# Key weights by chunks, the decay matrix in one run per partition, and the order of roots, low parts and copies around the group norm

**Profiler page.** One profiled execution on the slowest core, in us unless ns is written; L12 is line 12 of the kernel. 1 busy time (PEld: TensorE's weight loads), 2 busy tenths in 40 slices (PEclk: granted clock), 3 DMA queues, 4 the chain that ended last, 5 costly groups with the idle time before them and its releaser, 6 DMA issues.

```text
span 182.5 us, 3088 instructions; the slowest of 8 cores (175.9 to 182.5 us)
## 1 busy us (share of the span) xinstructions
PE 164.1 (90%) x1122; PEld 134.0 (73%) x1122; DVE 110.8 (61%) x236; ACT 113.9 (62%) x199; POOL 63.8 (35%) x72
## 2 busy tenths in 40 slices
PE   7499999999886991939999999999999999989991
PEld 7499999778786971827777997888886665547660
DVE  1389789994316735246426167977784493798841
ACT  4477762930648654039831899977959267789920
POOL 2846006343052554400002167549234152129200
PEclk9999999999999999796999999999999999999998
DMA  6899999898999999999992296599999200300003
GB/s 138 207 288 325 305 302 289 281 153 199 323 327 340 290 164 191 285 356 211 211 320 106 60 261 240 187 243 306 305 298 308 83 2 5 113 0 4 0 0 100
DMA packets 13167, 37.08 MB, mean 203 GB/s; under 512 B 2008, under 2 KB 4192, under 8 KB 13152
## 3 DMA queue, kind: packets, MB, share of 16 engines
q1 hardware_dynamic: 13120, 36.88, 72.5%
q10 hardware_dynamic: 32, 0.00, 0.0%
HBM read 34.08 MB, written 0.47 MB: 189 GB/s over the span
## 4 chain that ended last, share of the span: by engine, by line
PE 70%; DMA 18%; ACT 6%; DVE 2%; issue 1%; SPq 1%; DVEq 0%
DMA w_raw<-in_w_split 18%; PE psum L71 11%; PE psum L73 11%; PE psum L72 11%; PE psum L1354 6%; PE psum L1341 5%; PE psum L1298 4%; PE psum L1379 4%; PE psum L1320 4%; PE psum L1464 3%; PE psum L1324 3%; PE psum L1445 2%; ACT w_q L676 2%; ACT w_hi L622 2%; ACT h_g L762 1%
## 5 line engine op out<-in xcount | busy, mean ns | idle before, releaser
L622 ACT ACTIVATE w_hi<-w_raw 128x1024 fp32r<-128x1024 f32 (+2 forms) x19 | 19.3, 1024 | 29.0 <-DMA w_raw<-in_w_split 29.0
L812 DVE TENSOR_TENSOR w_lo<-w_raw,w_hi 128x1024 fp32r<-128x1024 f32 (+1 forms) x15 | 19.8, 1320 | 19.4 <-ACT w_hi L622 19.4
L947 DVE TENSOR_REDUCE small<-psum 112x1 f32<-112x750 f32 x16 | 14.9, 938 | 7.6 <-PE psum L1324 7.6
L560 POOL TENSOR_SCALAR f_raw<-f_raw,wq_inv 128x1024 f32<-128x1024 f32 x12 | 13.5, 1136 | 15.3 <-DMA f_raw<-in_w_ffn 10.0
L71 PE MATMUL psum<-xt_hi,w_hi 128*128 128x224 f32 x64 | 17.8, 278 | 1.2 <-ACT gate L651 1.2
L73 PE MATMUL psum<-xt_hi,w_lo 128*128 128x224 f32 x64 | 17.6, 275 | 0.0
L72 PE MATMUL psum<-xt_lo,w_hi 128*128 128x224 f32 x64 | 17.6, 275 | 0.0
L672 ACT ACTIVATE f_raw<-f_raw 128x1024 f32<-128x1024 f32 x16 | 16.8, 1048 | 0.0
L717 ACT ACTIVATE prob<-psum,small 112x750 f32<-112x750 f32 x16 | 14.2, 886 | 3.8 <-DVE small L947 3.5
L520 POOL TENSOR_TENSOR w_lo<-w_raw,w_hi 128x1024 fp32r<-128x1024 f32 (+1 forms) x4 | 8.4, 2112 | 15.2 <-ACT w_hi L622 15.2
L676 ACT ACTIVATE w_q<-f_raw,magic 128x1024 bf16<-128x1024 f32 x12 | 13.6, 1147 | 0.0
(11 more groups left out here) (175 smaller groups left out, 422.5 us busy)
## 6 DMA issues: line engine op xcount, KB each, us to landing
f_raw<-in_w_ffn SPq DMA_DIRECT2D x28, 512.0 KB, 11.5
w_raw<-in_w_split SPq DMA_DIRECT2D x19, 512.0 KB, 10.0
w_raw<-in_w_ffn SPq DMA_DIRECT2D x4, 512.0 KB, 11.0
tab<-in_xpos SPq DMA_DIRECT2D x2, 896.0 KB, 11.3
k_o<-k_e SPq DMA_DIRECT2D x8, 187.5 KB, 12.0
wq_f<-in_w_split SPq DMA_DIRECT2D x2, 512.0 KB, 18.1
dmat<-pw_scr SPq DMA_DIRECT2D x1, 784.0 KB, 12.0
k_e<-k_e SPq DMA_DIRECT2D x4, 187.5 KB, 8.4
```

Of the source, the lines that this page charges most:

```text
L560: pool.tensor_scalar(piece, piece, wq_inv[:, i // NF:i // NF + 1], MAGIC, ALU.mult, ALU.add).then_inc(wf_round_pool, 1)
L622: act.activation(flat(w_hi, n), flat(w_raw, n), ACT.Copy).then_inc(w_hi_done, 1)
L812: dve.tensor_tensor(flat(w_lo, n), flat(w_raw, n), raw(flat(w_hi, n)), ALU.subtract).then_inc(w_lo_dve, 1)
L947: dve.tensor_reduce(negmax[:, t, h:h + 1], score_row(u), AX.X, ALU.max, negate=True).then_inc(max_done, 1)
```

**Starting point.**

| | before |
|---|---|
| median of 3 runs | 185.85 us (183.32 to 197.71) |
| profiled execution: its own time | 184.32 us |
| span of the slowest core in it | 182.5 us (cores 175.9 to 182.5) |
| TensorE (PE) busy | 164.1 us, 90% |
| ScalarE (ACT), VectorE (DVE), GpSimd (POOL) busy | 113.9, 110.8, 63.8 us |
| granted TensorE clock, 66 to 82 us | 0.89 |
| granted TensorE clock, 82 to 90 us | 0.79 |
| granted TensorE clock, 90 to 145 us | 1.00 |
| DMA share, 8 to 90 us | 0.98 to 1.04 |
| DMA share, 90 to 107 us | 0.58 |
| chain that ended last: PE, DMA, ACT | 70%, 18%, 6% |

**Reference program.**

```python
def retention(hidden_states, w_qkv, w_gated, w_proj, decay):   # L = 224, 8 heads
    ...
    q, k = _xpos(q, k)
    expo = idx[:, None] - idx[None, :]
    dm = jnp.where(causal[None], decay[:, None, None] ** jnp.where(causal, expo, 0).astype(jnp.float32)[None], 0.0)
    retention = jnp.einsum('bhtd,bhsd->bhts', q, k) * scale * dm[None]
    out = jnp.einsum('bhts,bhsv->bhtv', retention, v)
    x = out.transpose(0, 2, 1, 3).reshape(Bsz, L, NH, HD_V)
    mu = x.mean(-1, keepdims=True)
    var = ((x - mu) ** 2).mean(-1, keepdims=True)
    normed = ((x - mu) / jnp.sqrt(var + EPS)).reshape(Bsz, L, VD)
    gate = jax.nn.silu(hidden_states @ w_gated.T)
    return gate * normed @ w_proj.T

def cross(x, context, Wq, Wk, Wv, Wo, bo):                     # context (750, 384)
    q, k, v = x @ Wq, context @ Wk, context @ Wv
    attn = jax.nn.softmax(jnp.einsum('bihd,bjhd->bhij', q, k) * SCALE, axis=-1)
    ...

def feed_forward(h):                                           # 512 -> 2048 -> 512
    # weight_quant: wq = clip(round(w / mean(|w|)), -1, 1); act_quant: rows rounded to 8 bits
    ...

x = x + retention(_layernorm(x), ...)
x = x + cross(_layernorm(x), ctx_768, ...)
x = x + feed_forward(_layernorm(x), ...)
```

**Modification.** The decay matrix is stored in SBUF with the rows' own pitch, T + TT values per head, so that one run of DROW values per partition covers all heads; the last head's run is T long. The slices of `s_decay` follow that pitch, and the region grows by 1,600 bytes per partition. Both key pieces are loaded, copied and subtracted in three chunks of 256 columns, each chunk of the first behind its context chunk, and TensorE waits by chunk. GpSimd computes the group-norm roots ahead of the low parts of pieces 17 and 18, one behind each group. The orders of ScalarE and VectorE change in the mixed stage: copies of results stand ahead of weight copies, and VectorE's low parts of pieces 14, 16 and 19 stand later. In the last stage the order of signs and of row maxima changes, and `keep_clock` issues 2 matmuls where it issued 8. Two semaphores are merged into others.

```diff
@@ -31,6 +31,7 @@
 HID = 2048
 HC = HID // 128
 EPS = 1e-5
+DROW = (H - 1) * (T + TT) + T
 MAGIC = 12582912.0
 QK_SCALE = DK ** -0.5
 NBIT = 8
@@ -55,12 +56,12 @@
 F_HOME = (SLOTS - 2, SLOTS - 1, 0, 1)
 F_ROUND = [F_SLOT[:n].count(slot) for n, slot in enumerate(F_SLOT)]
 F_BEFORE = [max([m for m in range(n) if F_SLOT[m] == F_SLOT[n]], default=None) for n in range(4 * NF)]
-Q_ORDER = (0, 1, 2, 3, 4, 5, 6, 7, 8, 9, 11, 12, 13, 14, 10, 15)
+Q_ORDER = tuple(range(16))
 Q_ON_POOL = (0, 1, 2, 3, 4, 5, 11, 12, 6, 7, 13, 14, 8, 9, 10, 15)
 assert sorted(Q_ON_POOL) == sorted(Q_ORDER)
 LO_ON_POOL = (13, 15, 17, 18)
 PT_SLOTS, PROB_SLOTS = 4, 3
-SPLIT = [n for n, p in enumerate(PIECES) if p[0] not in ("wq", "wo") and n != 1]
+SPLIT = [n for n, p in enumerate(PIECES) if p[0] not in ("wk", "wq", "wo")]
 
 
 def raw(ap):
@@ -154,13 +155,13 @@
         tab, qk_raw, qk_sin, qk_cos = (rv[n] for n in ("tab", "qk_raw", "qk_sin", "qk_cos"))
 
 
-        ra = region(37632,
+        ra = region(39232,
                     [("xn", [TT, NT, D], F32)],
                     [("pad_h", [128, 17664 // 4], F32), ("h_g", [TT, NT, HID], F32)],
                     [("pad_s", [128, 4 * (T + TT)], F32), ("nrm", [TT, 2, H, DV], F32)],
                     [("s_f", [TT, 4, T + TT], F32),
                      ("xt_hi", [128, KC, T], F32R), ("xt_lo", [128, KC, T], F32R), ("pad_nrm", [128, 256], F32),
-                     ("qk_f", [128, 2, KC, T], F32), ("v_f", [TT, 2, 1024], F32), ("dmat", [TT, H, T], F32)],
+                     ("qk_f", [128, 2, KC, T], F32), ("v_f", [TT, 2, 1024], F32), ("dmat", [TT, DROW], F32)],
                     [("pad_q", [128, (37120 - 2 * 4096) // 4], F32), ("wq_f", [128, 2, PIECE], F32)],
                     [("xn2", [TT, NT, D], F32), ("yt", [128, KC, T], F32)],
                     [("o_f", [128, KC, T], F32), ("cn", [TT, 2, D], F32), ("cr", [TT, 2, D], F32), ("xq_t", [128, KC, T], BF16),
@@ -205,10 +206,10 @@
         c_in = [sem(f"c_in{n}") for n in range(2 * CC)]
         w_in = [sem(f"w_in{s}") for s in range(SLOTS + 2)]
         W_LANDED = [16 * (ROUND[n] + 1) for n in range(len(PIECES))]
-        k_in = [sem("k_in0"), sem("k_in1"), w_in[SLOT[1]]]
+        k_in = [[sem(f"k_in{n}{c}") for c in range(CC - 1)] + [w_in[SLOT[n]]] for n in range(2)]
         f_in = [sem(f"f_in{s}") for s in range(FSLOTS + len(F_HOME))]
-        (init, held_dve, held_pool, w_hi_done, w_lo_dve, d_pow, d_step, d_scr, d_in) = (sem(n) for n in (
-            "init", "held_dve", "held_pool", "w_hi_done", "w_lo_dve", "d_pow", "d_step", "d_scr", "d_in"))
+        (init, held_dve, held_pool, w_hi_done, w_lo_dve, d_step, d_scr, d_in) = (sem(n) for n in (
+            "init", "held_dve", "held_pool", "w_hi_done", "w_lo_dve", "d_step", "d_scr", "d_in"))
         (ln_stats, ln_var, root_in, ln_rstd, xn_done, xt_full, xt_hi_done, xt_lo_done) = (sem(n) for n in (
             "ln_stats", "ln_var", "root_in", "ln_rstd", "xn_done", "xt_full", "xt_hi_done", "xt_lo_done"))
         (c_hi_done, c_lo_done, k_full, k_hi_done, k_lo_done, k_turn, k_dup, bv_full, bv_done) = (sem(n) for n in (
@@ -273,17 +274,17 @@
         def lo_made(n):
 
             made = [m for m in SPLIT if m <= n and (m in LO_ON_POOL) == (n in LO_ON_POOL)]
-            return (w_lo_pool, len(made)) if n in LO_ON_POOL else (w_lo_dve, len(made) + (CC if n > 1 else 0))
+            return (w_lo_pool, len(made)) if n in LO_ON_POOL else (w_lo_dve, len(made) + 2 * CC)
 
         def hi_made(n):
 
-            return w_hi_done, SPLIT.index(n) + 1 + (CC if n > 1 else 0)
-
-        def k_hi_made(c):
-            return w_hi_done, 2 + c
-
-        def k_lo_made(c):
-            return w_lo_dve, 2 + c
+            return w_hi_done, SPLIT.index(n) + 1 + 2 * CC
+
+        def k_hi_made(n, c):
+            return w_hi_done, n * CC + c + 1
+
+        def k_lo_made(n, c):
+            return w_lo_dve, n * CC + c + 1
 
         def last_unit(t):
@@ -399,12 +400,15 @@
                 c, half = n % CC, K_HALF[n // CC]
                 sp.dma_start(ctx_raw[:, c, half], ctx_rows[c][:, half]).then_inc(c_in[n], 16)
 
-            load_context(0)
-            load_piece(0)
-            load_context(1)
-            load_context(2)
+            def load_key_chunk(n, c):
+                part = slice(c * 256, (c + 1) * 256)
+                sp.dma_start(w_raw[:, SLOT[n], part], w_split[PIECE_AT[n]:PIECE_AT[n + 1]].rearrange("(p m) -> p m", p=128)[:, part]).then_inc(k_in[n][c], 16)
+
             for c in range(CC):
-                sp.dma_start(w_raw[:, SLOT[1], c * 256:(c + 1) * 256], w_split[PIECE_AT[1]:PIECE_AT[2]].rearrange("(p m) -> p m", p=128)[:, c * 256:(c + 1) * 256]).then_inc(k_in[c], 16)
+                load_context(c)
+                load_key_chunk(0, c)
+            for c in range(CC):
+                load_key_chunk(1, c)
             sp.dma_start(x_in_b[:, :, :], x_rows).then_inc(x_in, 16)
             for n in range(CC, 2 * CC):
                 load_context(n)
@@ -424,7 +428,7 @@
             for n in range(SLOTS + 3, SLOTS + 6):
                 load_piece(n)
             sp.wait_ge(d_scr, 16)
-            sp.dma_start(dmat[:, :, :], bass.AP(tensor=pw_scr.tensor, offset=0, ap=[[1, TT], [T + TT, H], [1, T]])).then_inc(d_in, 16)
+            sp.dma_start(dmat[:, :], bass.AP(tensor=pw_scr.tensor, offset=0, ap=[[1, TT], [1, DROW]])).then_inc(d_in, 16)
             for n in range(SLOTS + 6, 2 * SLOTS + 2):
                 load_piece(n)
@@ -535,15 +539,15 @@
                 pool.tensor_tensor(qk_cos[:, u % 2, :], qk_raw[:, u % 2, :], table, ALU.mult).then_inc(qk_cos_done, 1)
             pool.wait_ge(qk_rot, 4)
             pool.memset(raw(q_z[:, :, :, :]), 0.0)
-            for n in (13, 15, 17, 18):
-                w_split_lo(n)
-
+            w_split_lo(13)
+            w_split_lo(15)
             for g in range(2):
                 pool.wait_ge(gn_var, 8 * g + 8)
                 pool.sem_inc(held_pool, 1)
                 pool.tensor_scalar(gn_ve[:, g], gn_mv[:, g, :, :, 1], EPS, None, ALU.add).then_inc(root_in, 1)
                 pool.wait_ge(root_in, g + 2)
                 pool.tensor_tensor(gn_rs[:, g], gn_ve[:, g], mhalf[:TT, 0:8].rearrange("p (t h) -> p t h", t=2), ALU.pow).then_inc(gn_rstd, 1)
+                w_split_lo(17 + g)
 
             for t in range(NT):
                 pool.wait_ge(b_var, t + 1)
@@ -621,9 +625,10 @@
                 act.wait_ge(w_in[SLOT[n]], W_LANDED[n])
                 act.activation(flat(w_hi, n), flat(w_raw, n), ACT.Copy).then_inc(w_hi_done, 1)
 
-            def k_weight(c):
-                act.wait_ge(k_in[c], 16)
-                act.activation(w_hi[:, SLOT[1], c * 256:(c + 1) * 256], w_raw[:, SLOT[1], c * 256:(c + 1) * 256], ACT.Copy).then_inc(w_hi_done, 1)
+            def k_weight(n, c):
+                part = slice(c * 256, (c + 1) * 256)
+                act.wait_ge(k_in[n][c], 16)
+                act.activation(w_hi[:, SLOT[n], part], w_raw[:, SLOT[n], part], ACT.Copy).then_inc(w_hi_done, 1)
 
             def x_split():
                 for t in range(NT):
@@ -688,14 +693,14 @@
             act.dma_start(pw_decay, decay).then_inc(decay_in, 16)
             act.wait_ge(init, 5)
             table(ACT.Silu)
-            in_order((c_split, 0), (w, 0), (c_split, 1), (c_split, 2), (k_weight, 0), (k_weight, 1), (k_weight, 2), (k_split, 0), (k_split, 1), (c_split, 3), (c_split, 4), (c_split, 5),
+            in_order((c_split, 0), (k_weight, 0, 0), (c_split, 1), (k_weight, 0, 1), (c_split, 2), (k_weight, 0, 2), (k_weight, 1, 0), (k_weight, 1, 1), (k_weight, 1, 2), (k_split, 0), (k_split, 1), (c_split, 3), (c_split, 4), (c_split, 5),
                      (k_split, 2), (k_split, 3), (w, 2), (k_split, 4), (k_split, 5))
             x_split()
             in_order((w, 3), (k_split, 6), (w, 4), (w, 5), (k_split, 7), (w, 6), (qk_copy, 0), (w, 7), (qk_copy, 1), (w, 8),
-                     (qk_copy, 2), (w, 9), (qk_copy, 3), (w, 10), (v_copy, 0), (w, 11), (v_copy, 1), (w, 12), (v_copy, 2),
-                     (v_copy, 3), (w, 13), (silu, 0), (silu, 1), (f, 0), (w, 14), (silu, 2), (f, 1), (w, 15), (f, 2), (w, 16), (w, 17), (f, 3),
-                     (w, 18), (silu, 3), (f, 4), (normalise, 0), (bv_copy, 0), (w, 19), (bv_copy, 1),
-                     (g_split, 0), (g_split, 1), (f, 5), (bv_copy, 2), (normalise, 1), (bv_copy, 3), (table, ACT.Exp), (f, 6), (g_split, 2), (g_split, 3),
+                     (qk_copy, 2), (w, 9), (qk_copy, 3), (w, 10), (v_copy, 0), (w, 11), (v_copy, 1), (v_copy, 2), (v_copy, 3),
+                     (w, 12), (silu, 0), (w, 13), (silu, 1), (f, 0), (f, 1), (silu, 2), (w, 14), (w, 15), (f, 2), (w, 16), (silu, 3), (w, 17), (f, 3),
+                     (normalise, 0), (bv_copy, 0), (w, 18), (f, 4), (bv_copy, 1),
+                     (g_split, 0), (g_split, 1), (f, 5), (bv_copy, 2), (normalise, 1), (w, 19), (bv_copy, 3), (table, ACT.Exp), (f, 6), (g_split, 2), (g_split, 3),
                      (f, 7), (f, 8))
@@ -741,7 +746,7 @@
```

(63 more changed lines are left out.)

**Predicted.** TensorE was taken to set the pace, busy for 164.1 of 182.5 us. Gains of 4.3 + 2.9 + 2.5 + 0.7 + 1.3 = 11.7 us, less 2.5, took 185.85 to 176.6 us, range 172.5 to 181.5.

**After the run.** Faster: a run takes 4.2% less time than it did.

The changed kernel took 177.03 us (median of 4 runs, 175.81 to 178.73); on the same chip the kernel before took 184.75 us (median of 4, 183.32 to 197.71). The ratio is 0.958 with a 95% interval of 0.945 to 0.972: faster by about 4%. In some executions, whatever the kernel, some cores run at a granted clock of 0.81 to 0.88 and the time is some per cent longer: all 14 of the kernel before on the two chips of the experiments (195.7 and 197.7 us in the median) were such, and where the text compares times, it leaves such executions out. The profiled execution took 178.73 us, the slowest of its four. Its cores took 170.7 to 176.8 us, where those of before took 175.9 to 182.5 us.

What follows compares the result with a forecast made beforehand.

Steps and rivals of the forecast that it cites:

- The two waits: Group-norm stage: TensorE's waits for ScalarE's normalised heads, 4.3 us, and VectorE's gated heads, 2.9 us, should both go.
- The 4.3 us should go whole: Group-norm stage: GpSimd's root, ahead of two low parts, finishes near 64.5 us, removing the whole normalised-heads wait.
- The clock: Around the two group-norm idles the granted clock falls to 0.79 and 0.89; without idle there, 2.5 us come back.
- The start: First matmul waits 2.3 us for a whole key piece; loading by chunks starts it earlier, counted at 0.7 us.
- The filler: Last stage: six of eight filler matmuls go, giving 1.3 us if VectorE's reordered rounding is ready.
- The deduction: 2.5 us taken off: last projection piece or scans may end last; ScalarE is already busy from 107 to 145 us.
- The decay matrix was put off the path: Decay matrix load: moves more bytes in fewer runs, off the path; no time counted for it.
- The forecast's way to the other side: Full DMA stretch: loads land no earlier, TensorE waits elsewhere and keeps the clock loss; time about 183 us.

**Why the prediction was right, and where its terms were off.**

The forecast was 176.6 us, and the kernel takes 177.0 us: in its range, and near its middle. The main mechanism was named, but the terms added up to the total partly by chance. The forecast took 9.2 us off 185.85 us; the median of the kernel before stands at 184.75 us with a fourth run, so the gain was 7.7 us.

**The main cause** is the place of the last projection piece, number 19. In the kernel before, VectorE made its low part just ahead of the gating (the product of the turned heads with their gates), so the gating, and the context values and the projection behind it, could not start before the piece had landed, at 74 to 80 us. The change puts the piece behind the gating of the first heads. With its copy and low part put back ahead of that gating, and everything else of the change kept, the kernel took 182.6 us against 175.5 us in a like run on the same chip; TensorE waited 6.2 to 8.8 us for the gating, and came to the step behind the projection, the turned residual, at 96.5 us, against 96.0 us in the kernel before and 88.9 us in the changed one. With the piece behind the gating TensorE starts the projection at 74.3 us instead of 83.2 us, though the piece lands hardly earlier (median 76.9 instead of 78.1 us): on the slowest core it had done the rest of the context values and both tiles of the first half of the projection by 80.8 us, before the low part of the piece was ready (82.2 us).

**The two waits.** The forecast took 4.3 us, the wait for the normalised heads behind GpSimd's roots, and 2.9 us, the wait for the gating, as two terms that go whole. The 2.9 us stood on the slowest core alone; the other seven had 1.4 us or less. And the two are not independent. With the roots' move alone, TensorE came to the turned heads 4.0 us earlier and to the turned residual only 0.6 us earlier, as its wait for the gating grew to 4.1 to 6.6 us. With the move of piece 19 alone it came 2.6 us earlier, with the wait for the roots whole (3.4 to 5.9 us); on the two cores that kept the full clock it came as early as in the changed kernel. The whole change came 7.15 us earlier; the two singles make 3.2 us. A sum of terms from one trace doesn't show this. In all, TensorE's idle time from the first scores to the turned residual fell by 4.1 us, not by 7.2 us. The two moves together, without the rest, were not run. ScalarE's old order in the gate stage and the old load of the decay matrix cost no time when put back one by one, so what stays open is what the new places of pieces 16 and 18 add.

**"The 4.3 us should go whole"** was the step that failed most plainly: 1.1 to 1.2 us of that wait for the normalised heads stayed on every core. GpSimd's low part of piece 17 now starts right behind the root, in the same moment as VectorE's small operation that leads to the normalised heads, and that operation took 2.35 us instead of 0.17 us. With the low part moved behind both roots it took 0.17 us again and the wait went. The Trainium skill, page "SBUF — State Buffer", section "Who interferes with whom", states that a VectorE instruction with two SBUF inputs contends with a GpSimd instruction that reads SBUF, and that the one that comes second is blocked until the first ends. By that rule, the trace agrees: VectorE's operation (two operands in `small`) started at 62.34, GpSimd's low part ran from 62.24 to 64.66, and VectorE ended at 64.70.

**The clock.** 2.5 us were counted as given back, and this term was near: from the first scores to the turned residual TensorE was busy for 39.7 us before and for 37.0 us after with the same matmuls, 2.7 us less. On five of the eight cores the changed kernel's mean granted clock is 0.998 to 1.000, where before all cores had 0.970 to 0.981. On the other three, which wait 2.5 to 4.4 us at the projection's end, it is 0.990, with 0.79 from 82 to 90 us. In two of the three other executions of the changed kernel three cores had 0.986 to 0.990 too.

**The start**, where the first matmul no longer waits for a whole key piece, was counted at 0.7 us and gave 0.1 us: the first product starts about 1 us earlier (median 6.17 against 7.18 us), but TensorE turns the tokens at 18.84 us against 18.91. Behind its first product it now waits again for the low parts of later key chunks, 0.5 to 1.9 us on seven of the eight cores.

**The filler**, matmuls of the last stage whose result nothing reads, was counted at 1.3 us, and 0.7 us came. Six of the eight went (1.3 us), and then TensorE waited 0.6 us for rx, 0.2 us for xq_t and 0.4 us for rr, all small results that turn or quantise the second tile, where before it waited 0.6 us for xq_t alone; 1.0 us was given back ahead of the second layer, and 0.4 us won in it.

**What the forecast left out** is the stretch from the first to the last pair of scores, where result copies now stand ahead of weight copies on ScalarE: 13.55 us before, 10.81 us after. That looks like a gain of 2.7 us. With that order alone put back the stretch took 12.2 us, and the kernel 175.1 us, where a like run on the same chip with the new order took 175.5 us: the next wait, for the normalised heads, was shorter by 0.7 us, and no time was lost. So the omission cost the forecast nothing.

**The deduction** of 2.5 us for loads that land late was right in kind: 1.8 us were given back at the projection's end in the median, and none in the cross attention, which the forecast had named too. On the slowest core TensorE stood idle for 4.4 us there. It waited for heads 4 to 7, which don't use piece 19: VectorE gates them behind that piece's low part, and ScalarE copies them behind the piece's copy, a table load and a scan. The three cores with 2.5 to 4.4 us of it ended at 174.7 to 176.8 us, the other five at 170.7 to 172.6 us, and the slowest core sets the time. The decay matrix was put off the path, rightly: loaded in its old form in the changed kernel it gave 175.5 us and no mark of TensorE later. The forecast's way to the other side, loads that land no earlier, began as it said, but TensorE found other work to do, as the piece no longer stood ahead of it.

**What to carry to other kernels.**

When a piece of data lands at a fixed time, count the work that can be done without it, and put every instruction that needs it behind the last one that doesn't, on each engine that touches it; here one copy and one subtraction in the wrong place cost 7 us. The changed kernel does this for heads 0 to 3 only: the gating of heads 4 to 7 still stands behind the piece, and moving it would be the next thing to try. Two waits in a row for different things can be one knot: what loosening one brings can depend on the other, so test them alone and together before adding their times, and read them on all cores, not on the slowest alone. And when an operation is moved ahead on GpSimd, look at what VectorE does in the moment right after: what follows the moved one may be what holds VectorE.

**What the runs showed that I had not expected.**

- An instruction of 0.17 us can take 2.35 us. VectorE's operation on 112 x 8 values did so on all 8 cores beside GpSimd's low part of 2.42 us, and the pair of g_lo (the subtractions that make the low parts of the gated heads, 128 x 448) grew from 1.16 to 3.76 us beside the end of a root and one low part, and to 5.67 us beside two low parts. It holds the other way too: GpSimd's operation on 112 x 8 values, 0.27 us before, took 1.02 us in the changed kernel while VectorE made the low part of piece 14 or 16.
- The granted clock fell to 0.79 over 8 us after a single idle of 4.36 us, with matmuls of 512 columns at 0.63 us instead of 0.39 us. Two other cores had the same 0.79 with an idle of 2.5 and 2.6 us. With piece 19 put back ahead of the gating, an idle of 8.8 us went with 0.61 and 0.75 in the 8 us around and after it. Core 1 of the changed kernel, which waited for g_lo at most 0.7 us at a time, kept 1.00.
- A load issued earlier landed hardly earlier when the DMA share was full. The chain of waits of the changed kernel's core 5 (start us, us, work):

```profile
53.21 0.74 SPq L459
...
58.56 0.59 SPq L459
...
59.80 20.06 DMA w_raw<-in_w_split
```

Piece 19 was issued at about 59.8 us and landed 20.06 us later; before, on the slowest core, it was issued at 63.25 and took 15.80 us. In medians over the cores it was issued 2.9 us earlier and landed 1.2 us earlier. Ahead of it in the queue's order stand eight copies of keys, whose issues take from 53.21 to 59.15 us.
